# Router logits of a second expert stage carried through an attention, in a float32 transformer block on one core

## The chip, the cores and the metric

The kernel runs on one core of one Trainium2 chip. The metric is the device time of one execution in microseconds. Before the change it was 657.96 us as the median of three runs (657.86 to 658.0).

## The reference

The input x has 4 sequences of 1024 tokens with 256 features, in float32. The block is a sandwich of an expert stage, an attention and the same expert stage again, each behind a layer norm and each added to x:

```
x = x + 0.5 * moe(layernorm(x))
x = x + attention(layernorm(x))
x = x + 0.5 * moe(layernorm(x))

moe(x):  scores = x @ w_router.T                     # 8 experts
         weights = softmax over the two best scores, 0 elsewhere
         hidden = silu(x @ w_gate.T) * (x @ w_up.T)  # 8 experts x 96
         out = sum over experts of weight * hidden @ w_down

attention(x): Q = x @ WQ.T + bQ                      # 16 heads x 128
         K, V = x @ WK.T + bK, x @ WV.T + bV         # 4 groups x 128, repeated 4 times
         scores = Q K^T over all 2048 features at once, causal
         Z = softmax(scores) / sqrt(128) @ V
         out = Z @ proj
```

The attention has a single softmax over all heads' features together. So the weights can be folded: Q K^T needs only one 256x256 matrix A made of WQ and WK, and V @ proj needs only one 256x256 matrix B made of WV and proj.

## The kernel before

**Layout.** x lives in SBUF the whole time as 32 tiles of 128 tokens, 256 columns each. Every float32 matrix product is made of three products of halves: each operand is split into a high half (a copy in the type fp32r) and a low half (the difference), and high x high, high x low and low x high are summed in PSUM (split_terms, L81). ScalarE (ACT) makes the high halves, VectorE (DVE) the low ones, and GpSimd (POOL) some low ones.

**Expert stage (moe_phase, L322).** Four tiles are a chunk of 512 tokens, and there are 8 chunks. For a chunk, normalise (L226) scales the tokens, transposes (L267) turns them into x^T, and for each of 6 blocks of 128 hidden units PE (TensorE) makes a gate and an up product (product, L297, its matmuls at L304), ACT the silu (L494), DVE the product of the two (gate_up, L584), the weighing with the tokens' expert weights (weigh, L590), ACT the high half (hi, L498) and DVE the low half (low, L595). The down-projection (down, L727, its matmuls at L735) of a chunk runs during the next one: 4 tiles, each of 18 matmuls of 256 columns. DVE adds the result to x (residual, L598). The first gate may use a PSUM bank again when the silu two blocks before is done; up waits in the same way for gate_up.

**Router before.** While chunk c is worked on, the logits of chunk c+1 are made: logits (L279) multiplies the router's 16 columns (8 high, 8 low) with the 512 tokens of x^T in 4 matmuls (L284), logits_out (L158) copies the 16x512 result on ACT, logits_by_token (L288) transposes it in 4 small transposes (L293), and top_two (L240) on DVE sums the halves, finds the two best experts and makes their one-hot rows. pair_weights (L162) and token_weights (L135) make the weights of them on ACT and POOL, and weights_by_feature (L314) transposes these on PE in the next chunk. In PE's order the logits stand behind the products of block 2, and the transposes behind up of block 3. For chunk 0 of the second stage the same work stands in attention step 31.

**Fold (class Fold, L841).** In the last chunk of the first stage and behind it, ACT and POOL split wk, wq, wv, proj, bq and bv into halves (part_high, part_low), and PE makes with them (pe, L888, matmuls at L891) a row of biases and A, 36 matmuls of 258 columns, and a bias of V and B, 36 matmuls of 256 columns. Then come the transposes of attention's first four tiles (L827) and two of the last chunk's four down-projections; the other two come in the attention phase.

**Attention (attention_phase, L967).** 32 steps, one for each tile of 128 queries. In step g PE makes the values of tile g+1 (v, L1323, 6 matmuls of 258 columns, at L1294), transposes of a tile four ahead, transposes of the probabilities of step g-1 (L1360), in every second step the y of two tiles (L1311), the scores (L1346) and then values(g-1) (L1364, matmuls at L1373), the probabilities times the values for 1 to 8 key tiles. DVE takes the maximum (L1202), ACT the exponential (L1123) with the row's sum, DVE adds the result times the inverse of the sum to x (L1228). POOL makes the low half of the values (v_low, L1083). A shift that the maximum needs is carried as a 257th column of the values.

**What sets the order.** Each engine works through its own list in the order written out by hand; semaphores hold an instruction until what it needs is done, and everything behind it on its engine waits too. The loops of the second stage's middle chunks run on the engines.

## Time and profile before

| | |
|---|---|
| median of three runs | 657.96 us |
| profiled execution, its own time | 658.14 us |
| its span, first to last instruction | 656.3 us |
| PE busy | 648.9 us (99%), 4061 matmuls |
| DVE busy | 452.1 us (69%) |
| ACT busy | 242.9 us (37%) |
| POOL busy | 120.1 us (18%) |
| granted TensorE clock | 1.00 throughout |

The stages follow each other on PE: the first expert stage with the fold to about 240 us, the attention to about 427 us, the second expert stage to the end. Times are read in microseconds from the start of the span. A matmul's own duration (281 ns for 256 columns) is longer than the distance to the next one, since matmuls are pipelined; what PE's time consists of is the distance from start to start.

### The profile page before, as it was taken

How to read it: one execution, taken by the hardware profiler on the slowest of the kernel's cores; microseconds unless marked ns; L12 is line 12 of the kernel's file. 1: busy time of each engine (PE TensorE's matmuls, PEld its weight loads, DVE VectorE, ACT ScalarE, POOL GpSimd, SP SyncE). 2: the span in 40 equal slices, each digit the busy share in tenths (PEclk: the TensorE clock that was granted, in tenths of full speed). 3: DMA queues.
4: the chain of work that ended last, by engine and by line, in shares of the span. 5: the costliest groups of instructions: out<-in, count | busy, mean ns of one | idle time of the engine just before them, and what ended most of it. 6: DMA issues, size and time to landing. Idle time of an engine off the chain costs nothing.

```text
span 656.3 us, 11283 instructions
## 1 busy us (share of the span) xinstructions
PE 648.9 (99%) x4061; PEld 561.5 (86%) x4061; DVE 452.1 (69%) x1263; ACT 242.9 (37%) x519; POOL 120.1 (18%) x197
## 2 busy tenths in 40 slices
PE   9999999999999999999999999999999999999998
PEld 4787888978888898998998998888887978889788
DVE  5977686767747477876867867867676775866553
ACT  5424233332424334444445434353333232323321
POOL 1213040332103323321322302201011010110100
DMA  7380020000000000000000000000100000000001
GB/s 245 129 256 6 1 69 29 1 0 0 0 0 1 0 2 0 1 1 1 1 1 1 3 0 2 0 1 1 33 1 32 21 11 32 0 32 0 32 1 65
DMA packets 17019, 16.72 MB, mean 25 GB/s; under 512 B 1744, under 2 KB 16464, under 8 KB 16976
## 3 DMA queue, kind: packets, MB, share of 16 engines
q1 hardware_dynamic: 15600, 14.33, 6.8%
q10 hardware_dynamic: 1376, 1.84, 0.9%
q8 instruction: 25, 0.41, 0.3%
q14 instruction: 18, 0.15, 0.1%
HBM read 11.96 MB, written 4.19 MB: 25 GB/s over the span
## 4 chain that ended last, share of the span: by engine, by line
PE 92%; DVE 5%; ACT 1%; issue 1%; POOL 0%; ACTq 0%; DVEq 0%; POOLq 0%
PE s L304 38%; PE q L735 20%; PE s L1346 8%; PE q L1373 8%; PE s L1294 3%; PE q L1294 3%; PE q L1360 3%; PE q L284 2%; PE q L275 2%; PE s L774 1%; PE q L317 1%; PE s L891 1%; PE q L293 1%; DVE moe_gu L584 1%; DVE moe_hid L590 1%
## 5 line engine op out<-in xcount | busy, mean ns | idle before, releaser
L304 PE MATMUL s<-xt_hi,gu_hi 128*128 128x512 f32 x384 | 124.2, 404 | 0.0
L304 PE MATMUL s<-xt_lo,gu_hi 128*128 128x512 f32 x384 | 121.0, 395 | 0.1
L304 PE MATMUL s<-xt_hi,gu_lo 128*128 128x512 f32 x384 | 120.6, 395 | 0.0
L584 DVE TENSOR_TENSOR moe_gu<-moe_sg,s 128x512 f32<-128x512 f32 x96 | 65.7, 684 | 77.1 <-PE s L304 46.8
L498 ACT ACTIVATE moe_h_hi<-moe_hid 128x512 fp32r<-128x512 f32 x96 | 60.7, 632 | 155.2 <-DVE moe_hid L590 154.2
L735 PE MATMUL q<-dn_hi,moe_h_hi 128*128 128x256 f32 x384 | 110.0, 287 | 1.0 <-DVE moe_h_lo L595 0.8
L735 PE MATMUL q<-dn_hi,moe_h_lo 128*128 128x256 f32 x384 | 107.9, 281 | 0.0
L735 PE MATMUL q<-dn_lo,moe_h_hi 128*128 128x256 f32 x384 | 107.7, 281 | 0.0
L304 PEld LDWEIGHTS s<-xt_lo,gu_hi 128*128 128x128 f32 x384 | 72.0, 188 | 17.7 <-DVE xt_lo L237 0.4
L304 PEld LDWEIGHTS s<-xt_hi,gu_lo 128*128 128x128 f32 x384 | 72.0, 187 | 17.6
L304 PEld LDWEIGHTS s<-xt_hi,gu_hi 128*128 128x128 f32 x384 | 68.3, 188 | 15.4 <-issue 0.5
L494 ACT ACTIVATE moe_sg<-s 128x512 f32<-128x512 f32 x96 | 56.5, 589 | 51.7 <-PE s L304 50.5
L735 PEld LDWEIGHTS q<-dn_hi,moe_h_hi 128*128 128x128 f32 x384 | 72.4, 189 | 2.8 <-DVE moe_h_lo L595 1.7
L595 DVE TENSOR_TENSOR moe_h_lo<-moe_hid,moe_h_hi 128x512 fp32r<-128x512 f32 x96 | 69.2, 721 | 6.7 <-ACT moe_h_hi L498 5.1
L735 PEld LDWEIGHTS q<-dn_lo,moe_h_hi 128*128 128x128 f32 x384 | 72.5, 189 | 0.5
L735 PEld LDWEIGHTS q<-dn_hi,moe_h_lo 128*128 128x128 f32 x384 | 72.3, 188 | 0.0
L590 DVE TENSOR_TENSOR moe_hid<-moe_gu,q 128x512 f32<-128x512 f32 x96 | 65.4, 682 | 3.9 <-PE q L317 0.5
L600 DVE TENSOR_TENSOR x<-q,x 128x256 f32<-128x256 f32 (+1 forms) x64 | 27.0, 423 | 45.9 <-PE q L735 45.9
L1373 PE MATMUL q<-att_v_hi,att_pt_hi 128*128 128x256 f32 x144 | 43.1, 300 | 0.8 <-DVE att_pt_lo L1217 0.3
L1123 ACT ACTIVATE att_prob<-s,att_bias 128x128 f32<-128x128 f32 (+7 forms) x32 | 23.8, 742 | 52.3 <-DVE att_bias L1209 52.3
L1373 PE MATMUL q<-att_v_hi,att_pt_lo 128*128 128x256 f32 x144 | 40.6, 282 | 0.0
L1373 PE MATMUL q<-att_v_lo,att_pt_hi 128*128 128x256 f32 x144 | 40.6, 282 | 0.0
(203 smaller groups left out, 1060.2 us busy)
## 6 DMA issues: line engine op xcount, KB each, us to landing
x<-in_x SPq DMA_DIRECT2D x7, 512.0 KB, 3.6
out<-x SPq DMA_DIRECT2D x7, 512.0 KB, 2.9
moe_raw_gu<-in_wq SPq DMA_DIRECT2D x3, 512.0 KB, 8.0
moe_raw_gu<-in_proj SPq DMA_DIRECT2D x3, 512.0 KB, 5.9
wq_proj<-in_w_down SPq DMA_DIRECT2D x1, 768.0 KB, 10.9
moe_raw_gu<-in_w_gate ACTq DMA_DIRECT2D x1, 640.0 KB, 7.1
moe_raw_gu<-in_w_up ACTq DMA_DIRECT2D x1, 640.0 KB, 9.1
wk<-in_wk SPq DMA_DIRECT2D x1, 512.0 KB, 3.9
```

What stands on the lines that cost most here:

```text
L304: last = self.nc.tensor.matmul(out, self.w[a][:, k, block_of], b[:, par, k, :], start=i == 0, stop=i == len(terms) - 1)
L494: nc.scalar.activation(sg[:, fb % 2, :], gate_ps[fb % 2], ACT.Silu).then_inc(silu_done, 1)
L498: nc.scalar.activation(h_hi[:, par, fb, :], hid[:, fb % 2, :], ACT.Copy).then_inc(hi_done, 1)
L584: nc.vector.tensor_tensor(gu[:, fb % 2, :], sg[:, fb % 2, :], up_ps[fb % 2], ALU.mult).then_inc(gu_done, 1)
L590: nc.vector.tensor_tensor(hid[:, fb % 2, :], gu[:, fb % 2, :], wb_ps, ALU.mult).then_inc(hid_done, 1)
L595: nc.vector.tensor_tensor(h_lo[:, par, fb, :], hid[:, fb % 2, :], as_f32(h_hi[:, par, fb, :]), ALU.subtract).then_inc(lo_done, 1)
L600: nc.vector.tensor_tensor(x[:, c * CT + k, :], dn_ps[k % 2][:, 0:D], x[:, c * CT + k, :], ALU.add).then_inc(dn_free, 1)
L735: last = nc.tensor.matmul(dn_ps[t % 2][:, 0:D], a[:, par, fb, t * P:(t + 1) * P], w[b][:, fb, :], start=i == 0, stop=i == len(terms) - 1)
L1123: nc.scalar.activation(prob[:, g % 2, 0:n], s_ps[g % 2][:, 0:n], ACT.Exp, bias=bias[:, g % 2:g % 2 + 1], accum_out=total[:, g % 2:g % 2 + ...
L1294: last = nc.tensor.matmul(out, a, b, start=n == 0, stop=n == len(pairs) - 1)
L1346: nc.tensor.matmul(s_ps[g % 2][:, c0:c0 + width], q, keys, start=m == 0, stop=False, skip_group_check=True)
L1373: last = nc.tensor.matmul(pv_ps, p[:, k, :], w[:, slot, :], start=k + m == 0, stop=k == i and m == 2)
```

## The change

The logits of the second expert stage are linear in what the attention adds to x, up to the layer norm's scale. The change makes use of that:

- The router's weights are centred (their mean over the 256 features is taken off), so that the layer norm's mean drops out. Where the logits are then needed, they are x times the centred router, times the token's 1/std.
- x gets 8 further columns in SBUF (264 in place of 256, XW) that hold x times the centred router.
- Those of the residual part come from v(): the fold's matrix B gets 8 columns with the centred router itself, so that v() gives the normalised x times it, in 8 columns behind the values. POOL multiplies them by the token's std (carry_logits) and writes them to x's columns.
- Those of the attention's output come from values(): the fold multiplies proj by the centred router (proj_by_router), puts the result beside proj, and the values get 8 columns of it. residual adds 264 columns in place of 256.
- The shift's column moves to 272, and v() has 274 columns in place of 258.
- In the second stage, normalise multiplies the carried columns by 1/std on DVE, and top_two starts from them. logits, logits_out, logits_by_token and the sum of halves are gone there, and in attention step 31. The wait for the low half of x^T that logits had is kept as a wait of its own.
- The last chunk of the first stage gets the work for the router: its sum over the features by 2 matmuls with ones (router_sum), its centring and halves on DVE and ACT, 8 transposes of the folded proj, their halves on ACT and DVE, 16 matmuls of 16 columns, and a sum of halves on DVE. For this the splitting of wv is moved behind these.
- The first transposes of the attention use other banks, one of the last chunk's down-projections stands before the attention phase in place of two, three in it, and the fold waits for the chunk's last weighing ahead of the bias of V.

The core of the diff:

```diff
+XW = D + E
@@ normalise, top_two
+        if self.carried is not None:
+            self.nc.vector.tensor_tensor(buf["lg"][:, :, :], self.carried[:, bass.ds(c * CT, CT), :],
+                                         buf["rstd"][:, :].rearrange("p (k o) -> p k o", o=1).broadcast_to([P, CT, E]),
+                                         ALU.mult).then_inc(self.lg_done, 1)
...
+        else:
+            dve.wait_ge(self.lg_done, c + 1)
+            nc.vector.memset(buf["spare2"][:, :], 0.0)
@@ moe_phase, ACT
                 if last and fold is not None:
-                    fold.part_high(act, "wv", [(att_in, 16 * 9), (up_made, FB * (CHUNKS - 1))])
-                    fold.part_high(act, "bv", [])
+                    fold.router_high(act)
+                    for k in range(KD):
+                        fold.proj_t_high(act, k, misc_ps)
+                    fold.part_high(act, "bv", [(att_in, 16 * 9)])
                     fold.part_high(act, "bq", [(bq_folded, R - 1)])
                     fold.part_high(act, "wk", [(wk_ready, 2), (dn_made, CT * (CHUNKS - 1))])
                     fold.part_high(act, "wq", [(folded, R - 1)])
                 silu(c, 2)
-                if not last:
+                if not last and prep.carried is None:
                     prep.logits_out(act, c + 1, misc_ps)
...
                 silu(c, 4)
                 if not last:
                     prep.pair_weights(act, c + 1)
+                elif fold is not None:
+                    fold.part_high(act, "wv", [(att_in, 16 * 9), (fold.proj_r_made, 1)])
+                    fold.part_high(act, "proj_r", [(fold.proj_r_done, 1)])
@@ moe_phase, DVE
+                    if last and fold is not None and k == 0:
+                        fold.router_centred(dve, misc_ps)
+                    if last and fold is not None and k == 2:
+                        fold.proj_t_low(dve, 0, misc_ps)
...
+                if last and fold is not None:
+                    fold.proj_t_low(dve, 1, misc_ps)
@@ moe_phase, PE
                         down(c - 1, 1 - par, t)
+                    if last and fold is not None:
+                        if t == 0:
+                            fold.router_sum(pe, misc_ps, w["rt"])
+                        elif t % 2:
+                            fold.proj_transposes(pe, t // 2, misc_ps, ident)
...
                 hidden(c, par, 2)
-                if not last:
+                if not last and prep.carried is not None:
+                    pe.wait_ge(prep.xt_lo_done, KD * (c + 2))
+                elif not last:
                     prep.logits(pe, c + 1, 1 - par, misc_ps)
+                elif fold is not None:
+                    fold.proj_by_router(pe, misc_ps)
@@ Fold
+    def proj_by_router(self, pe, bank):
+        pe.wait_ge(self.proj_t_lo_done, KD)
+        pe.wait_ge(self.router_lo_done, 1)
+        terms = [(k, t) for t in (self.proj_t_hi, self.proj_t_lo) for k in range(KD)]
+        for g in range(NG):
+            for i, (k, t) in enumerate(terms):
+                last = self.nc.tensor.matmul(bank[:, g * 2 * E:(g + 1) * 2 * E], t[:, k, g * P:(g + 1) * P],
+                                             self.rc_t[:, k, :], start=i == 0, stop=i == len(terms) - 1)
@@ attention_phase, POOL
+            def carry_logits(t):
...
+                scale = std[:, t % 2:t % 2 + 1]
+                nc.gpsimd.tensor_tensor(scale, squared, inverse_, ALU.mult).then_inc(std_done, 1)
+                pool.wait_ge(std_done, t + 1)
+                pool.wait_ge(v_f_done, t + 1)
+                nc.gpsimd.tensor_tensor(xs[:, t, D:XW], v_f[:, t % 2, XW:SHIFT], scale.broadcast_to([P, E]), ALU.mult)
+
             def v_low(t):
+                carry_logits(t)
@@ attention_phase, PE
             for g in range(STEPS):
-                if g == STEPS - 1:
-                    prep.logits(pe, 0, 0, prep_bank)
...
-                if g == STEPS - 1:
-                    prep.logits_by_token(pe, 0, prep_bank)
...
+            pe.wait_ge(prep.xt_lo_done, KD)
             prep.first_gate(pe, s_ps[0][:, 0:CN])
```

## Rows read from the trace of the kernel before

**Rows 1.** the page: busy time of each engine (us, share of the span), and the chain that ended last

```profile
PE 648.9 (99%) x4061; PEld 561.5 (86%) x4061; DVE 452.1 (69%) x1263; ACT 242.9 (37%) x519; POOL 120.1 (18%) x197
...
PE 92%; DVE 5%; ACT 1%; issue 1%; POOL 0%; ACTq 0%; DVEq 0%; POOLq 0%
```

**Rows 2.** waits of PE: engine, line, waited for, us in total, times, longest

```profile
PE q L1360 <- ACT att_prob L1123: 1.0, 1, 1.0
PE q L735 <- DVE moe_h_lo L595: 0.8, 1, 0.8
```

**Rows 3.** timeline of PE, a steady chunk of the second stage: start, us, engine, line, shapes, count

```profile
497.10 0.63 PE L284 MATMUL q<-xt_hi,rt 128*16 128x512 f32 x2
...
498.02 0.63 PE L304 MATMUL s<-xt_hi,gu_hi 128*128 128x512 f32 x2
...
500.36 0.63 PE L304 MATMUL s<-xt_hi,gu_lo 128*128 128x512 f32 x2
...
501.83 0.62 PE L304 MATMUL s<-xt_lo,gu_hi 128*128 128x512 f32 x2
```

**Rows 4.** timelines of PE and ACT, attention step 31

```profile
419.79 0.63 PE L284 MATMUL q<-xt_hi,rt 128*16 128x512 f32 x2
...
420.73 0.93 PE L1360 MATMUL q<-ident,att_prob 128*128 128x128 f32 x7
...
420.13 0.19 ACT L1123 ACTIVATION_READ_ACCUMULATOR att_prob<-s,att_bias 128x1 f32 x1
```

**Rows 5.** timelines of DVE and PE, chunks 0 and 1 of the second stage

```profile
447.31 0.22 DVE L247 TENSOR_REDUCE lg<-q 128x32 f32<-128x64 f32 x1
...
455.48 0.68 DVE L595 TENSOR_TENSOR moe_h_lo<-moe_hid,moe_h_hi 128x512 fp32r<-128x512 f32 x1
...
456.81 0.28 PE L735 MATMUL q<-dn_hi,moe_h_hi 128*128 128x256 f32 x1
```

**Rows 6.** timelines of DVE and PE, a steady chunk's end

```profile
511.09 0.69 DVE L595 TENSOR_TENSOR moe_h_lo<-moe_hid,moe_h_hi 128x512 fp32r<-128x512 f32 x1
...
512.99 0.28 PE L735 MATMUL q<-dn_hi,moe_h_hi 128*128 128x256 f32 x1
```

**Rows 7.** groups of instructions of PE, one of the three forms of values()

```profile
L1373 PE MATMUL q<-att_v_hi,att_pt_hi 128*128 128x256 f32 x144 | 43.1, 300 | 0.8 <-DVE att_pt_lo L1217 0.3
```

**Rows 8.** timeline of PE, the fold and the first v() and y()

```profile
227.62 0.28 PE L891 MATMUL q<-moe_h_hi,bq_hi 128*128 128x258 f32 x1
...
231.92 0.28 PE L891 MATMUL s<-proj_hi,bv_hi 128*128 128x256 f32 x1
...
236.01 0.61 PE L827 MATMUL q<-ident,xn 128*128 128x128 f32 x4
...
241.11 0.41 PE L1294 MATMUL q<-b_hi,xt_hi 128*128 128x258 f32 x2
...
241.84 0.40 PE L1294 MATMUL s<-xt_hi,a_hi 128*128 128x256 f32 x2
...
243.26 0.28 PE L735 MATMUL q<-dn_hi,moe_h_hi 128*128 128x256 f32 x1
```

**Rows 9.** timeline of PE, eight transposes and what follows

```profile
428.87 1.03 PE L1360 MATMUL q<-ident,att_prob 128*128 128x128 f32 x8
...
430.20 0.63 PE L304 MATMUL s<-xt_lo,gu_hi 128*128 128x512 f32 x2
```

**Rows 10.** timelines of DVE and PE, handover to the attention

```profile
234.46 1.38 DVE L231 TENSOR_SCALAR xn<-x,mv,rstd 128x256 f32<-128x256 f32 x4 [1.42 <-POOL rstd L132]
...
238.28 0.68 DVE L705 TENSOR_TENSOR xt_lo<-q,xt_hi 128x512 fp32r<-128x512 f32 x1
...
239.00 0.28 PE L735 MATMUL q<-dn_hi,moe_h_hi 128*128 128x256 f32 x1
```

**Rows 11.** timelines of POOL and DVE, last chunk of the first stage

```profile
204.79 2.39 POOL L886 TENSOR_TENSOR proj_lo<-wq_proj,proj_hi 128x1024 fp32r<-128x1024 f32 x1 [4.04 <-ACT proj_hi L881]
...
205.83 1.89 DVE L595 TENSOR_TENSOR moe_h_lo<-moe_hid,moe_h_hi 128x512 fp32r<-128x512 f32 x1
```

More of the change, by code:

```diff
@@ L319, in weights_by_feature, with moe_phase @@
         return last
-def moe_phase(nc, block, name, x, consts, w, banks, prep, warm, load=None, store=None, fold=None, after=None):
+def moe_phase(nc, outer, block, name, x, consts, w, banks, prep, warm, load=None, store=None, fold=None, after=None):
     put_off = fold is None
@@ L361, in moe_phase @@
             raw_rt = sb("raw_rt", [P, KD, E])
+            fold.router_in(raw_rt, (xt_hi, xt_lo), sb)
             x_in = prep.x_in
@@ L466, in _ @@
                         add_head_group(1, 2)
+                        pool.wait_ge(folded, 2 * (R - 1))
+                        nc.gpsimd.memset(as_f32(fold.ones), 1.0).then_inc(fold.ones_set, 1)
             prep.token_weights(pool, CHUNKS - 1, wb_made)
             if load is not None:
-                for n in ("proj", "wv", "bv", "bq", "wk", "wq"):
+                for n in ("proj", "bv", "bq", "wk", "wq", "wv", "proj_r"):
                     fold.part_low(pool, n)
@@ L832, in _ @@
                     down(CHUNKS - 2, 0, t)
-            if fold is not None:
-                pe.wait_ge(fold.row_read, 1)
-            for t in range(len(halves) if fold is not None else CT):
+            for t in range(1 if fold is not None else CT):
                 down(CHUNKS - 1, 1, t)
@@ L874, in raw, with halves, router_in @@
             return self.aw[n][:, 0, :].rearrange("p (g o) -> p g o", o=1)
+        if n == "proj_r":
+            return self.proj_r[:, :, :]
         return self.aw[n][:, :, :]
+    def halves(self, n):
+        hi, lo = self.parts[n]
+        return (hi[:, :, 0:D], lo[:, :, 0:D]) if n == "proj" else (hi[:, :, :], lo[:, :, :])
+    def router_in(self, raw_rt, xt, sb):
+        self.proj_t_hi, self.proj_t_lo = (t[:, 0, :, :] for t in xt)
+        ones = sb("ones", [P, P], F32R)
+        self.ones = ones[:, :]
+        self.raw_rt = raw_rt
+        self.sum_r, self.rc = sb("sum_r", [P, E]), sb("rc", [P, KD, E])
+        self.rc_t = sb("rc_t", [P, KD, 2 * E], F32R)
@@ new lines, in router_high, with proj_transposes @@
+    def router_high(self, act):
+        act.wait_ge(self.centred, 2)
+        self.nc.scalar.activation(self.rc_t[:, :, 0:E], self.rc[:, :, :], ACT.Copy).then_inc(self.router_hi_done, 1)
+    def proj_transposes(self, pe, k, bank, ident):
+        if k == 0:
+            pe.wait_ge(self.centred, 1)
+        need(pe, self.proj_t_lo_done, k)
+        for g in range(NG):
+            last = self.nc.tensor.transpose(bank[:, g * P:(g + 1) * P], self.aw["proj"][:, g, k * P:(k + 1) * P], ident[:, :])
+        last.then_inc(self.proj_t_made, 1)
@@ L909, in pe @@
         last.then_inc(self.made, 1)
[L910 removed]
+        for gates_and_ups_read in used[2]:
+            pe.wait_ge(*gates_and_ups_read)
+        for n in ("bv", "proj", "wv", "proj_r"):
             pe.wait_ge(self.part_lo[n], 1)
@@ L930, in act @@
             copy(self.a_hi[:, m, :], a_ps[m][:, 0:D], ACT.Copy)
-            last = copy(self.b_f[:, m, D:D + 1], a_ps[m][:, D:D + 1], ACT.Copy)
+            last = copy(self.b_f[:, m, self.SHIFT:self.SHIFT + 1], a_ps[m][:, D:D + 1], ACT.Copy)
         last.then_inc(self.high, 1)
@@ L934, in act @@
         for m in range(KD):
-            last = copy(self.b_f[:, m, 0:D], b_ps[m], ACT.Copy, scale=HS ** -0.5)
+            last = copy(self.b_f[:, m, 0:XW], b_ps[m], ACT.Copy, scale=HS ** -0.5)
         last.then_inc(self.high, 1)
```

168 lines of the change are left out of this document (113 added, 55 removed).

## The prediction

> **What bounds the kernel now.** I read the busy times first. [rows 1] TensorE (PE) is busy 99% of the span and the chain that ended last is 92% PE. The table of waits comes second: PE has two sizeable ones behind its own work, 1.0 us on an exponential and 0.8 us on a low half of the hidden units [rows 2]. So time is saved only where PE issues less, and lost wherever PE issues more or a chain on VectorE (DVE), ScalarE (ACT) or GpSimd (POOL) is left too late. Each edit is therefore priced in PE's distance from start to start, not in its busy time, which overlaps.
>
> **What goes: the second stage's logits.** In a steady chunk four 128x512 matmuls of L284 take 498.02 - 497.10 = 0.92 us. Around the four small transposes of L293, two pairs of products and the transposes take 501.83 - 500.36 = 1.47 us; the ten matmuls from 498.02 to 500.36 pace at 0.234 us, so two pairs are 0.93 and the transposes cost 0.54 us [rows 3]. Together 1.46 us, in chunks 0 to 6 of the second stage: 10.2 us. Chunk 0's own logits stand in attention step 31: 0.94 + 0.54 = 1.48 us.
>
> Not all of that comes back. Step 31's four matmuls start at 419.79, and behind them stand the transposes of step 30's probabilities, which need the exponential that ends at 420.13 + 0.19 = 420.32 [rows 4]. With about 0.1 us for the signal PE would wait some 0.6 us, a little less (0.07) because the values in front of it get wider. So step 31 gives 0.9 us. DVE's top-two work now runs on carried logits; in step 31 it delays the next maximum by about 0.3 us, which the first gate's 1.4 us of matmuls covers.
>
> The other place is chunk 0 of the second stage. From L247's reduce at 447.31 to the last low half at 455.48 (0.68 us, done 456.16) DVE and ACT follow each other without waiting for PE, and the down-projection that needs that half starts at 456.81 [rows 5]. PE arrives 1.46 us earlier, at 455.35. The chain gets shorter only by the removed reduce and its settling (about 0.26 us), so it is done near 455.9, plus a 0.06 us signal. A new PE stall of 0.6 us is next. In steady chunks the same chain starts from a product that PE has just ended (up(c,3)) and moves with it by 0.92 us; its low half is done at 511.09 + 0.69 = 511.78 and the down-projection starts at 512.99 [rows 6]. Slack 1.2 us; PE's later gain of 0.54 takes from it and the shorter chain gives back 0.26, so 0.9 us is left and nothing waits. The product that scales the carried columns (a 128x32 DVE operation per chunk, about 0.2 us) sits ahead of the normalisation in DVE's slack. The wait on the low half of x^T that the logits made stays, in the same place.
>
> **What comes: wider matmuls.** v() has 32 x 6 matmuls whose width goes from 258 to 274, values() has 3 x 144 = 432 [rows 7] from 256 to 264, the fold 36 from 256 to 264. A column costs (0.234 - 0.118) / 256 = 0.45 ns, 0.118 being the pace of the twelve 256-wide y matmuls from 241.84 to 243.26 [rows 8]. That is 192 x 16 x 0.45 = 1.4, 432 x 8 x 0.45 = 1.6 and 0.1: 3.1 us, of which 0.1 vanishes in the 1.0 us wait of step 29 [rows 2]. Low end: 0, because the 256-wide pace itself varies by place between 0.1136 (36 matmuls, 231.92 to 236.01) and 0.118, more than 8 columns cost. High end: the 258-wide matmuls pace at 4.30 / 36 = 0.1194 in the fold and at 0.73 / 6 = 0.122 in v(), 3.4 to 5.8 ns over 256 for two columns [rows 8]. As a step paid once by each matmul that leaves 256 that is 468 x 3.4 to 5.8 = 1.6 to 2.7 us more; as a slope of 1.7 ns a column it is 11.6 us. I take 0.45, since 512 against 256 is the longest lever.
>
> **What comes: the router's weights, in the last chunk of the first stage.** PE issues 2 matmuls (sum of the router), 8 transposes and 16 matmuls of 16 columns, each behind a load of 128x128. Eight such transposes take 430.20 - 428.87 - 0.467 = 0.86 us, 0.108 each, paced by their loads [rows 9]. So 0.22 + 0.88 (two groups of four, 0.44 each) + 1.75 = 2.85 us. High end by L293's 0.135 each: 3.5; low end 2.0, if the 16 columns let PE run on.
>
> Waits there: ACT first has to copy the router and two halves of proj^T before wk and wq, with silu(2) behind them: 1.7 us later than now, of which 1.1 is PE's own extra work ahead of the second copy (0.22 + 0.88) and 0.6 the copy. PE needs silu(2) only at gate(4), two products and the router matmuls later. wv's copy waits for proj_by_router, with hi(4) and silu(5) behind it; by then that group is 4 us old. On DVE the centring waits for ACT 0.3 us ahead of a residual, which PE needs one down-projection later. proj_by_router needs the second low half of proj^T; I place it at 219.0 on today's clock and PE at 220.3 after gate and up 2. All covered; without cover each costs its own 0.3 to 1.7 us. The memset of ones falls where POOL idles.
>
> **The handover to attention.** Everything shifts by 2.9 us. The first transposes follow on the fold at 236.01 while their input, started at 234.46 for 1.38 us, is done at 235.84: slack 0.1 [rows 10]. The fold is 0.1 longer, so this holds. The fold's new wait for the last weighing (its v bias now uses the bank of the weights) comes 4.3 us of matmuls (231.92 - 227.62) after the last product, and DVE ends that weighing about 2.3 us after it; the second transposes' wait for row_read may cost 0.05. Then PE has only one down-projection (to 239.00) instead of two before v(0), which needs the low half that DVE ends at 238.28 + 0.68 = 238.96 [rows 10]. DVE now has a memset, a copy and wider operands ahead of it (0.2 us): a stall of 0.2, with 0 and 0.5 as its ends. v(0) and y(0), 2.1 us, cover the second half; the three remaining down-projections come behind, and attention's own statistics start earlier. POOL gets two small operations ahead of each v_low (0.2 us each), beside ACT's copy that v_low waits for anyway: nothing.
>
> **Sum.** -10.2 - 0.9 + 0.6 (chunk 0) + 3.0 + 2.85 + 0.2 = -4.45 us. The profiled execution took 658.14 us (span 656.3 and 1.8 around it), so 653.7; the median is 0.2 lower: 653.6.
>
> **Rivals.**
> 1. A stall at the handover. POOL's subtraction of proj and DVE's low half overlap today: POOL from 204.79 for 2.39 us, DVE's 0.69 us operation took 1.89 [rows 11] and PE lost the 0.8 us of rows 2. The subtraction of wv (as long as that of proj) moves from an idle place to the last products; by my placing it starts 0.3 us after a low half has begun. If it starts first, DVE is held up to 2.4 us, about 2 of which reach the first transposes: 655.7. For it: the narrow margin. Against: ACT's queue puts wv's copy behind silu(4). The Trainium skill ("SBUF — State Buffer", Terms, shared port pair) has VectorE and GpSimd take an exclusive lock for a whole instruction, which would also put the loser behind here; the row agrees.
> 2. The DVE-ACT chain becomes the bound in all seven chunks, 0.6 us in each as in chunk 0, where I see 0.9 us of slack: 3.6 us more, 657.2.
> 3. Slower: columns beyond 256 are dear. Without the columns the sum is -7.5 us over 6816 column-matmuls, so the change turns slower from 1.1 ns a column. At 1.7 ns it is 653.6 + 8.5 = 662. For it: the 258-wide rows. Against: 512-wide ones. As a step only, 655.7.
> 4. Columns free or small matmuls cheap: 3.1 + 0.8 less at most, say 651.5.
>
> **Chances.** Forecast (652.6 to 654.8) 0.62; rival 1 or the step of rival 3, 0.15; rival 2, 0.09; rival 3 as a slope 0.05; rival 4, 0.09. Range 652.0 to 656.6. A measurement here tells 0.2%, 1.3 us, from no change: faster 0.88, same 0.07, slower 0.05.
>
> **What would show it.** L284 and L293 halved in count; PE start to start 1.46 us shorter per steady chunk; a PE wait on moe_h_lo near 0.6 us in chunk 0 and on att_prob near 0.6 us in step 31; values at 0.122 us a matmul, v() at 0.128 or less; the 16 router matmuls in 1.75 us. PE waits on xn or on xt_lo above 0.5 us at the handover would prove rival 1, waits on moe_h_lo in every chunk rival 2.

## The result and the profile after

The changed kernel takes 650.37 us (median of 4, 650.07 to 650.71) against 657.98 (657.86 to 658.02) for the kernel before beside it: a ratio of 0.9884, 95% interval 0.9872 to 0.9895. That is 7.6 us less. The forecast was 4.4 us less, 653.6, with 652.0 as the low end of its range; the direction was right, the size was not. The profiled execution took 650.07 us, its span is 648.3.

From the page of the changed kernel (busy time and share of the span; the chain that ended last), to be held against [rows 1]:

```profile
PE 639.7 (99%) x4023; PEld 559.0 (86%) x4023; DVE 454.5 (70%) x1271; ACT 239.4 (37%) x515; POOL 132.8 (20%) x263
...
PE 90%; DVE 5%; ACT 1%; DMA 1%; issue 1%; ACTq 0%; DVEq 0%
```

PE is still busy 99% of the span. Its waits in the changed kernel (engine, line, waited for, us in total, times, longest), against [rows 2]:

```profile
PE q L1504 <- ACT att_prob L1269: 1.4, 2, 1.0
PE s L816 <- POOL warm_ones L436: 1.3, 1, 1.3
PE q L768 <- DVE moe_h_lo L619: 1.2, 2, 0.8
PE q L309 <- ACT lg_t L167: 0.4, 1, 0.4
PE q L1517 <- DVE att_pt_lo L1361: 0.3, 1, 0.3
PE q L1452 <- DVE att_xn L1319: 0.2, 1, 0.2
```

Two waits are new where the prediction put them: a second one on att_prob (step 31) and a second one on moe_h_lo (chunk 0 of the second stage). The 0.4 on lg_t is in the opening and is not the change's: the kernel before with 1024 unused bytes behind x (below) has 0.8 there, the changed kernel with a narrower v() 1.4, and several kernels of either kind have none. PE's first transposes of logits, behind it, start at 14.07 before and at 13.91 after. There is no wait on xt_lo at the handover.

Where the time went is read at points that both kernels have: PE's start of the fold, of v(1) and of the second stage's first gate. Changed kernel, timeline of PE:

```profile
229.28 0.28 PE L1016 MATMUL q<-moe_h_hi,bq_hi 128*128 128x258 f32 x1
...
249.51 0.41 PE L1438 MATMUL q<-b_hi,xt_hi 128*128 128x274 f32 x2
...
429.88 0.40 PE L320 MATMUL s<-xt_hi,gu_hi 128*128 128x512 f32 x1
```

The kernel before has the first at 227.62 [rows 8], and the other two here:

```profile
247.53 0.40 PE L1294 MATMUL q<-b_hi,xt_hi 128*128 128x258 f32 x2
...
427.46 0.40 PE L304 MATMUL s<-xt_hi,gu_hi 128*128 128x512 f32 x1
```

| stretch | before | after | difference | forecast |
|---|---|---|---|---|
| start to the fold | 227.62 | 229.28 | +1.66 | +2.85 |
| fold to v(1) | 19.91 | 20.23 | +0.32 | +0.33 |
| v(1) to the first gate | 179.93 | 180.37 | +0.44 | +1.95 |
| first gate to the end of the span | 228.84 | 218.42 | -10.42 | -9.6 |
| span | 656.3 | 648.3 | -8.0 | -4.45 |

So the changed kernel is 3.5 us faster than forecast, spread over three of the four stretches. Nothing that the change does in the first stretch could make it faster; that was the first thing to explain.

### The profile page after: what moved, and what is told of

It reads as the page before. It is cut to its first block, busy times and chain, and to the rows that moved or that the text cites. A ratio compares the mean times of both kernels' runs of the same rounds, so it can differ in the third digit from the quotient of the medians.

```text
span 648.3 us, 11295 instructions
## 1 busy us (share of the span) xinstructions
PE 639.7 (99%) x4023; PEld 559.0 (86%) x4023; DVE 454.5 (70%) x1271; ACT 239.4 (37%) x515; POOL 132.8 (20%) x263
## 4 chain that ended last, share of the span: by engine, by line
PE 90%; DVE 5%; ACT 1%; DMA 1%; issue 1%; ACTq 0%; DVEq 0%
PE s L320 38%; PE q L768 20%; PE q L1517 8%; PE s L1490 7%; PE s L1438 3%; PE q L1438 3%; PE q L1504 3%; PE q L291 2%; DMA moe_raw_gu<-in_w_up 1%; PE q L300 1%; PE q L333 1%; DVE moe_gu L608 1%; DVE moe_hid L614 1%; DVE moe_h_lo L619 1%; PE s L1016 1%
## 5 line engine op out<-in xcount | busy, mean ns | idle before, releaser
L768 PE MATMUL q<-dn_hi,moe_h_hi 128*128 128x256 f32 x384 | 109.5, 285 | 1.5 <-DVE moe_h_lo L619 1.2
L768 PE MATMUL q<-dn_hi,moe_h_lo 128*128 128x256 f32 x384 | 106.9, 278 | 0.0
L768 PE MATMUL q<-dn_lo,moe_h_hi 128*128 128x256 f32 x384 | 106.9, 278 | 0.0
L768 PEld LDWEIGHTS q<-dn_hi,moe_h_hi 128*128 128x128 f32 x384 | 72.1, 188 | 3.7 <-DVE moe_h_lo L619 1.8
L768 PEld LDWEIGHTS q<-dn_lo,moe_h_hi 128*128 128x128 f32 x384 | 72.2, 188 | 0.5
L768 PEld LDWEIGHTS q<-dn_hi,moe_h_lo 128*128 128x128 f32 x384 | 72.0, 188 | 0.0
L1517 PE MATMUL q<-att_v_hi,att_pt_hi 128*128 128x264 f32 x144 | 43.5, 302 | 1.0 <-DVE att_pt_lo L1361 0.3
L1517 PE MATMUL q<-att_v_lo,att_pt_hi 128*128 128x264 f32 x144 | 41.0, 285 | 0.0
L1517 PE MATMUL q<-att_v_hi,att_pt_lo 128*128 128x264 f32 x144 | 40.8, 283 | 0.0
```

The lines of the kernel that those rows point to most:

```text
L768: last = nc.tensor.matmul(dn_ps[t % 2][:, 0:D], a[:, par, fb, t * P:(t + 1) * P], w[b][:, fb, :], start=i == 0, stop=i == len(terms) - 1)
L1517: last = nc.tensor.matmul(pv_ps, p[:, k, :], w[:, slot, :], start=k + m == 0, stop=k == i and m == 2)
```

## The experiments

**Something unchanged runs at another pace.** The down-projections (L735, L768 after) are the same matmuls in both kernels, 128x256, 18 to a tile of tokens. The first and the last row here bound one tile, the matmul that opens it and the product behind it, in the first stage. Kernel before, timeline of PE:

```profile
157.83 0.37 PE L735 MATMUL q<-dn_hi,moe_h_hi 128*128 128x256 f32 x1
...
160.05 0.39 PE L304 MATMUL s<-xt_hi,gu_hi 128*128 128x512 f32 x1
```

Changed kernel:

```profile
157.10 0.36 PE L768 MATMUL q<-dn_hi,moe_h_hi 128*128 128x256 f32 x1
...
159.23 0.40 PE L320 MATMUL s<-xt_hi,gu_hi 128*128 128x512 f32 x1
```

2.22 against 2.13 us. Taken over the matmul rows inside a tile (start to start, the tile's ends left out), a tile of the kernel before paces at 118.3 ns, its single distances jumping between 115 and 123. In the changed kernel a tile goes in one of two ways: 113.3 ns without any scatter (10 of 27 tiles of the first stage from 40 us on, 10 of 32 of the second), or 117.7. Means 116.1 and 116.4 ns.

The change makes x wider by 32 bytes a tile, 1024 bytes per partition in all, and widens v's and proj's operands. Everything allocated behind them moves. "Distance" below is the start address of the matmul's weight operand (the hidden halves, h_hi and h_lo) less that of its moving operand (dn_hi, dn_lo), modulo 256 bytes. It was 96 before and is 192 after. The experiments with unused bytes change nothing else; each pad is this edit, with n = bytes / 4:

```diff
         fold = Fold(nc, aw, banks, sb, sem)
+        sb("pad", [P, n])
```

> The kernel before with one unused tensor of 32 bytes per partition placed ahead of the two MoE phases' buffers; nothing else. The hidden halves h_hi and h_lo, from which every down-projection loads its weights, then start at 163776 and 188352 instead of 163744 and 188320 in each partition, so both begin on a multiple of 64 bytes, as they do in the changed kernel. Theory 1 (part of the time that I missed is a faster pace of the unchanged 256-wide down-projection matmuls, and that pace hangs on where their operands lie): some 2 us faster than before, 656.0, with the down-projections of both stages at 113 to 115 ns instead of 117 to 118. Theory 2 (the pace hangs on what stands around those matmuls in time, not on where the operands lie): 658.0, within 0.5. Theory 3 (the pace differs from run to run): the traces of this and of the next two kernels show it, independent of the pad.

Measured: 658.16 us, ratio 1.0004 (0.9994 to 1.0013). Tiles at 118.7 ns. Being a multiple of 64 is not it.

> The kernel before with two unused tensors, 1024 bytes per partition behind x and 864 ahead of the MoE phases' buffers. All the MoE weights, x's transposes and the hidden halves then lie at exactly the addresses of the changed kernel. Theory 1 (addresses set the pace): 655.5 to 656.5, and the down-projections at the same paces as after the change (about 113 ns in tiles 1 and 2 of a chunk of stage 2, 116.6 and 117.7 around them). Theory 2 (neighbours in time set it): 658.0, within 0.5, with the paces of the kernel before.

The second pad, `sb("pad_x", [P, 256])`, stands behind x. Measured: 656.26 us, ratio 0.9975 (0.9965 to 0.9985). Tiles at 117.0 ns, 5 and 6 of them at 113.3. So with not one instruction altered the kernel before gains 1.6 us from where its tensors lie.

> The changed kernel with one unused tensor of 32 bytes per partition ahead of the MoE phases' buffers, so that h_hi and h_lo start 32 bytes past a multiple of 64, as they did before. Theory 1: 652.0 to 652.5, the down-projections back at 117 to 118 ns. Theory 2: 650.4, within 0.5.

Measured: 651.11 us (0.9897 of the kernel before, 0.9880 to 0.9913), tiles at 116.9 ns, none at 113.3: some 0.7 us, less than half of what theory 1 said.

> The kernel before with 96 unused bytes per partition ahead of the MoE phases' buffers: h_hi starts at 163840, a multiple of 256 as in the changed kernel, and the down-projection weights stay where they were (75072). With 32 bytes nothing changed (658.16, inner pace of a down-projection tile 118.6 ns), with 1024 bytes behind x and 864 here it was 656.26 (117.0 ns). Theory P (the position of the hidden halves modulo 256 bytes sets the pace): 656.3, tiles at 113.3 or 117.7 ns as in that kernel. Theory Q (the position of the down-projection weights, or of both to each other, sets it): 658.0 and 118 to 119 ns.

Measured: 656.38 us, ratio 0.9975 (0.9965 to 0.9985), tiles at 116.8 and 117.0 ns. Theory P as worded holds, 96 bytes are enough.

> The kernel before with 1024 unused bytes per partition behind x and nothing ahead of the MoE phases: everything behind x lies 1024 bytes higher, so each address keeps its position modulo 1024; the down-projection weights start at 76096, where the changed kernel has them, h_hi at 164768. Theory P (the hidden halves' position modulo 256 bytes, here 160 as before): 658.0, 118.3 ns. Theory Q (the weights' own address): 656.3, 117.0 ns or less. Theory R (only the sum of both shifts does it): 658.0 here and with the 96 bytes.

Measured: 658.21 us, ratio 1.0001 (0.9992 to 1.0011), 118.5 and 118.3 ns. A shift of both operands by a multiple of 256 does nothing: Q and R fall.

> The changed kernel with 160 unused bytes per partition ahead of the MoE phases' buffers: h_hi at 165792, 160 past a multiple of 256, the position it had before the change; the down-projection weights stay at 76096 (64 past such a multiple, as always). Theory P (the hidden halves' position modulo 256 sets the pace of the down-projections, and the change moved it by chance from 160 to 0): this is the change without its accident of layout, 650.4 + 1.7 = 652.1, tiles at 118.3 ns and none at 113.3. Rival (the good position helps only in the kernel before, or the changed kernel's pace has another source): 650.4 to 651.1, as with 32 bytes.

Measured: 652.60 us (0.9913; 0.9897 to 0.9930), 118.3 and 118.6 ns, no tile at 113.3.

> The changed kernel with 160 unused bytes per partition behind x: h_hi at 165792 as in the kernel with 160 bytes ahead of the MoE phases, but the down-projection weights move by the same 160 bytes to 76256 (224 past a multiple of 256). Theory P (only the hidden halves' own position counts): 652.1 and 118.3 ns. Theory S (what counts is the position of the hidden halves and the weights to each other, the two operands of one matmul): 650.4, with tiles at 113.3 and 117.7 ns as in the changed kernel.

Here the pad of 160 bytes stands behind x. Measured: 650.46 us (0.9885; 0.9868 to 0.9901), 116.5 and 116.4 ns, 8 and 10 tiles at 113.3: the changed kernel's own time. P falls in its wording and S stands: h_hi lies at 165792 in this kernel and in the one before it, and only the distance to the weights of the down-projection differs. The same tile as above, with 160 bytes ahead of the MoE phases:

```profile
157.97 0.37 PE L768 MATMUL q<-dn_hi,moe_h_hi 128*128 128x256 f32 x1
...
160.19 0.39 PE L320 MATMUL s<-xt_hi,gu_hi 128*128 128x512 f32 x1
```

and with 160 bytes behind x:

```profile
157.12 0.36 PE L768 MATMUL q<-dn_hi,moe_h_hi 128*128 128x256 f32 x1
...
159.25 0.40 PE L320 MATMUL s<-xt_hi,gu_hi 128*128 128x512 f32 x1
```

2.22 us, the tile of the kernel before, against 2.13, that of the changed one.

> The changed kernel with 64 unused bytes ahead of the MoE phases: h_hi 64 past a multiple of 256, the same position as the down-projection weights have. Known so far, mean inner pace of a tile by that position: 0: 116.1 to 117.0 ns, 32: 116.9, 160: 118.3, 192: 118.65. If the pace follows the position smoothly, 64 lies at 116.5 to 117.5 and the time at 650.8 to 651.5; if equal positions of both operands matter, it is either the best (113.3 throughout, 648.5) or the worst (over 119, 653).

Measured: 654.24 us (0.9939; 0.9923 to 0.9956), 119.6 and 119.7 ns, each single distance 120 in most of a tile. Not smooth, and the worst so far. Tiles 1 and 2 of the same chunk, 36 matmuls, the transpose behind them as the second row:

```profile
153.69 0.36 PE L768 MATMUL q<-dn_hi,moe_h_hi 128*128 128x256 f32 x1
...
158.08 0.60 PE L291 MATMUL q<-ident,xn 128*128 128x128 f32 x4
```

> The changed kernel with 128 unused bytes ahead of the MoE phases: h_hi 128 past a multiple of 256. If the pace follows the position smoothly between 32 (116.9 ns) and 160 (118.3), about 118 ns and 651.5 to 652; if only a multiple of 128 is wanted, as at 0, 650.4 with tiles at 113.3.

Measured: 648.46 us (0.9852; 0.9835 to 0.9868), 21 of 27 and 29 of 32 tiles at 113.3, means 114.3 and 113.8 ns. The same two tiles:

```profile
152.49 0.37 PE L768 MATMUL q<-dn_hi,moe_h_hi 128*128 128x256 f32 x1
...
156.67 0.60 PE L291 MATMUL q<-ident,xn 128*128 128x128 f32 x4
```

4.39 us at distance 0, 4.18 at distance 64.

> The changed kernel with 96 unused bytes ahead of the MoE phases: the down-projections' weight operand stands 32 bytes past the moving one modulo 256. By that distance the mean inner pace of a tile was so far 0: 119.6 ns, 64: 114, 96: 118.3, 128: 118.65, 192: 116 to 117, 224: 116.9. If good distances are multiples of 64 other than 0 and 128, 32 is a jittery one like 96: 118 ns and 652. If the pace falls evenly from 0 to 64, 117 ns and 651. If 64 is only the edge of a good stretch, 113.3 throughout and 648.0.

Measured: 652.93 us (0.9925; 0.9909 to 0.9942), 118.3 ns. The 160 of the last expectation below gave 119.9. The whole map:

| distance (bytes, mod 256) | pace in a tile, stage 1 / 2 (ns) | tiles at 113.3 | kernels and time (us) |
|---|---|---|---|
| 0 | 119.6 / 119.7 | 0 | changed + 64: 654.24 |
| 32 | 118.3 / 118.3 | 0 | changed + 96: 652.93 |
| 64 | 114.3 / 113.8 | 50 of 59 | changed + 128: 648.46 |
| 96 | 118.3 / 118.3 | 0 | before: 658.0; changed + 160: 652.60 (118.3 / 118.6) |
| 128 | 118.7 / 118.7 | 0 | before + 32: 658.16 |
| 160 | 119.9 / 119.9 | 0 | changed + 224, step 31's logits back: 654.68 |
| 192 | 116.1 to 117.0 | 11 to 20 of 59 | before + 96: 656.38; changed: 650.37 |
| 224 | 116.9 / 116.9 | 0 | changed + 32: 651.11 |

**Does the rule reach the other matmuls?** It would be worth most in the 1152 gate and up matmuls, and it could be the cause in the attention. In the next four kernels a helper pads ahead of a tensor up to a given position modulo 256:

```diff
+def at(nc, sb, n, r):
+    gap = (r - (nc.sbuf_base + 31) // 32 * 32) % 256
+    if gap:
+        sb(f"at_{n}", [P, gap // 4])
...
+        at(nc, sb, "x", 64)
         buf = prep_buffers(sb)
         fold = Fold(nc, aw, banks, sb, sem)
+        at(nc, sb, "h", 128)
```

> The changed kernel with unused bytes so that in every gate and up matmul the weight operand (gu_hi, gu_lo) starts 64 bytes past the moving operand (xt_hi, xt_lo) modulo 256, and the same for the hidden halves against the down-projection weights; the rest of the attention's operands fall where they fall. Before and after the change the gates and ups stood at 224. Rule under test, from the down-projections (difference weights less moving operand modulo 256: 0 119.6 ns, 64 114, 96 118.3, 128 118.65, 192 116 to 117, 224 116.9): it holds for the 512-wide matmuls too. Their inner pace is 233.3 ns with a 230, 234, 235 pattern; twice 113.3 would be 226.7. If the rule holds: 648.5 (with the hidden halves at 64) - 1152 x 6.6 ns = 640.9. If 512-wide matmuls are long enough to hide whatever it is: 648.0 to 648.5.

Measured: 648.25 us (0.9851; 0.9835 to 0.9868). Gates and ups pace at 233.3 ns, as in every one of these kernels (233.1 to 233.4). The rule does nothing for the 512-wide ones; only the down-projections are a little better (113.8 and 113.5, 55 of 59 tiles at 113.3).

> The changed kernel with the hidden halves 64 bytes past the down-projection weights as in the 648.46 us run, and with the attention's operands placed by the same rule: slots of the values 1280 bytes apart at 0, the transposed probabilities at 64, xt at 96 in all three places, y's and the scores' weights at 160, v's moving operand at 32. Gates and ups stay at 224. If the rule holds for 256- to 274-wide matmuls of the attention: values 121.7 to 117 ns (432 x 4.8 = 2.1 us), v 127.5 to 121 (192 x 6.5 = 1.2), y 116.9 to 113.3 (0.7), some of it given back in waits for the exponentials, which were already seen to grow when v or the values got cheaper: 648.5 - 3 = 645.5, between 644.5 and 646.5. If the miss in the attention stage has nothing to do with placement: 648.0 to 648.5.

Measured: 648.24 us (0.9850; 0.9833 to 0.9866). values() 121.7 to 121.0 ns, y 116.0 to 115.4, but v 127.3 to 129.1; the attention stretch is 180.15 us against 180.37. Nothing of the 3 us. (The step was read from the down-projections; 264- and 274-wide matmuls with other neighbours don't follow it.)

> Both placements together (x transposed at 0, gates, ups, y, scores at 64, v's moving operand at 192, values at 0 and probabilities at 64, hidden halves at 128 against 64). If the rule holds throughout: 648.5 - 7.6 - 3 = 638; the chunk in stage 2 may by then wait for VectorE and ScalarE (whose chain does not get shorter), which would leave 639 to 642.

Measured: 648.37 us (0.9850; 0.9833 to 0.9866). All four kernels at distance 64 lie within 0.2 us of each other; one pad of 128 bytes gives all there is.

> The kernel before the change with the same placement of all operands. It tells what the change itself is worth when neither kernel has a better or worse layout by accident. By the terms of the prediction, without the layout: removed matmuls -10.2 - 0.9, added +0.4, +3.0, +2.85, so the kernel with the change is 4.5 to 6 us faster than this one (from the sized runs: 658.0 against 652.6 with the hidden halves at the same distance of 96 in both is 5.4). This one then 643.5 to 644.5 if the changed one is 638 to 639.

Measured: 652.85 us (0.9918; 0.9902 to 0.9935), 114.1 and 114.2 ns, gates 233.2. In this kernel the 256-wide values() came to 117.1 ns from 119.2 and the attention is 0.9 us shorter, where the 264-wide ones didn't gain. The kernel before with this placement, PE at v(1) and at the second stage's first gate:

```profile
245.59 0.28 PE L1307 MATMUL q<-b_hi,xt_hi 128*128 128x258 f32 x1
...
424.60 0.39 PE L310 MATMUL s<-xt_hi,gu_hi 128*128 128x512 f32 x1
```

The changed kernel with it:

```profile
249.19 0.29 PE L1451 MATMUL q<-b_hi,xt_hi 128*128 128x274 f32 x1
...
429.57 0.39 PE L326 MATMUL s<-xt_hi,gu_hi 128*128 128x512 f32 x1
```

The attention stretch is 179.01 and 180.38 us: 1.37 more with the change, where the table above has 0.44. So a part of that small growth is again where operands lie: this placement makes the old kernel's attention 0.9 us shorter and the changed one's not. With the same placement the change takes 4.5 us off (652.85 to 648.37); with distance 96 in both, 5.4 by the medians of 658.03 and 652.60 (5.7 by the ratio 0.9913, 4.6 to 6.8 by its interval); with 192 in both, 6.0 (656.38 to 650.37, from different sets of runs).

**The attention: are the columns cheap, or hidden?**

```diff
-                    for m, (p, w) in enumerate(split_terms(pt_hi, pt_lo, v_hi, v_lo)):
-                        last = nc.tensor.matmul(pv_ps, p[:, k, :], w[:, slot, :], ...
+                        last = nc.tensor.matmul(pv_ps[:, 0:D], p[:, k, :], w[:, slot, 0:D], ...
```

> The changed kernel with the 432 matmuls of values() 256 columns wide instead of 264, and the residual on those 256 columns; buffers and strides stay as they are, so the carried logits miss the attention's share. The forecast priced a column at 0.45 ns: 8 x 0.45 ns x 432 = 1.56 us, 650.4 - 1.55 = 648.85 (theory A). If wider matmuls cost less than the prediction had it, and that is the miss of the attention stage (theory B): 649.4 or more, a step of at most 2.3 ns in the group of values() where theory A has 3.6.

Measured: 649.63 us (0.9869; 0.9852 to 0.9885). values() came from 121.7 to 118.3 ns, 0.43 ns a column, theory A's price. The stretch from v(1) to the first gate, however, got only 0.77 us shorter (180.37 to 179.60), not 1.56.

```diff
-                pairs = [(a[four][:, k, cols], w[:, k, :])
+                pairs = [(a[four][:, k, cols], w[:, k, 16:VW])
...
-                group(v_ps[:, 0:VW], pairs).then_inc(v_made, 1)
+                group(v_ps[:, 16:VW], pairs).then_inc(v_made, 1)
```

> The changed kernel with the 192 matmuls of v() 258 columns wide instead of 274 (columns 16 to 273, so what the values get in columns 0 to 15 is left over from the bank's earlier use). By the forecast's 0.45 ns for a column: 192 x 16 x 0.45 = 1.4 us, 649.0 (theory A). If the columns are cheaper (theory B), 649.7 or more. Columns at 0.45 ns in both this kernel and the one with narrow values would leave the missing 1.5 us of the attention stage to the unchanged matmuls beside them (y(), scores(), transposes) and to the waits of step 31.

Measured: 650.10 us (0.9879; 0.9862 to 0.9895). v() came from 127.3 to 119.7 ns, 0.47 ns a column, theory A again; the stretch got 0.53 us shorter (to 179.84), not 1.4. So the columns cost what was forecast, and each of the two kernels gives back only half of their price or less. Where some of it goes shows in a step behind a short one. PE and ACT, kernel before (the scores of the step are done; v, one pair of transposes and the transposes of the probabilities follow, and these need the exponential, whose last part is the accumulate row):

```profile
299.44 0.41 PE L1294 MATMUL q<-b_hi,xt_hi 128*128 128x258 f32 x2
...
300.17 0.38 PE L1308 MATMUL s<-ident,att_xn 128*128 128x128 f32 x2
300.37 0.19 ACT L1123 ACTIVATION_READ_ACCUMULATOR att_prob<-s,att_bias 128x1 f32 x1
...
300.62 0.44 PE L1360 MATMUL q<-ident,att_prob 128*128 128x128 f32 x2
```

The changed kernel:

```profile
301.77 0.41 PE L1438 MATMUL q<-b_hi,xt_hi 128*128 128x274 f32 x2
...
302.53 0.38 PE L1452 MATMUL s<-ident,att_xn 128*128 128x128 f32 x2
302.69 0.19 ACT L1269 ACTIVATION_READ_ACCUMULATOR att_prob<-s,att_bias 128x1 f32 x1
...
302.94 0.44 PE L1504 MATMUL q<-ident,att_prob 128*128 128x128 f32 x2
```

The changed kernel with narrow v():

```profile
302.10 0.40 PE L1438 MATMUL q<-b_hi,xt_hi 128*128 128x258 f32 x2
...
302.83 0.38 PE L1452 MATMUL s<-ident,att_xn 128*128 128x128 f32 x2
303.02 0.19 ACT L1269 ACTIVATION_READ_ACCUMULATOR att_prob<-s,att_bias 128x1 f32 x1
...
303.27 0.33 PE L1504 MATMUL q<-ident,att_prob 128*128 128x128 f32 x1
```

From v's first matmul to the probabilities' transposes it is 1.18, 1.17 and 1.17 us: wide or narrow, the start is 0.06 us behind the exponential's end (300.56, 302.88, 303.21). Two transposes alone would take 0.22 and leave PE ready at 300.39, 302.75 and 303.05, so PE waits 0.23, 0.19 and 0.22. The table of waits lists none of these, since the last matmul's own duration covers most of the gap (in the kernel before the pair lasts until 300.17 + 0.38 = 300.55, and the next starts at 300.62); they are seen only from start to start. In the kernel before 15 of 31 steps have such a gap ahead of those transposes or the pair before them. Added up, the three kinds of distance (v to the probabilities' transposes, v to the pair, the pair to the probabilities' transposes) took 9.29 us before and 8.86 after, although an ordinary one behind v grew by 8 ns with v's last matmul (0.24 us in all); so 0.66 us of widening vanished there, about 0.5 of it directly ahead of the probabilities' transposes. With narrow v() or narrow values() the sum is back at 9.29. With the same placement in both kernels it goes from 9.29 to 8.73.

**The two sized waits and the removed group.**

```diff
                 if not last and prep.carried is not None:
-                    pe.wait_ge(prep.xt_lo_done, KD * (c + 2))
+                    prep.logits(pe, c + 1, 1 - par, misc_ps)
```

> The changed kernel with the four logits matmuls of the next chunk put back in each of stage 2's seven chunks, at their old place ahead of gate 3, with a result that nothing reads (28 matmuls, no copy and no small transposes). By the prediction's row the group costs 0.92 us each: 650.4 + 7 x 0.92 = 656.8 (theory A). If part of the miss is that removing this group also quickened what stood around it (theory B), more than that comes back: 657.5 or more. If the group was partly hidden (theory C), 655 or less.

Measured: 656.62 us (0.9979; 0.9969 to 0.9989), and 6.3 us more in the second stage by the trace. 7 x 0.93 = 6.5, less the stall of chunk 0, which is gone (0.58 us from start to start; the table of waits has moe_h_lo with 0.8 once), is 5.9. The rest fits the pace: with the group back only 2 of 32 tiles run at 113.3, at the same distance of 192, and the mean goes from 116.4 to 117.5 ns, 0.6 us over 576 matmuls. So what stands around the tiles also chooses between the two ways, where the distance allows both.

> The changed kernel with the four logits matmuls of stage 2's first chunk put back at the start of the attention's last step (result unread), and with 224 unused bytes ahead of the MoE phases (distance 160 between the down-projections' operands), which acts only on the two MoE stages; the two are read in stretches of the trace of their own. Step 31: the changed kernel waits 0.39 us there for the exponentials ahead of the probabilities' transposes, so of the 0.94 us only 0.55 should lengthen the attention stage (v(1) to the first gate 180.4 to 180.95); if nothing is hidden, 181.3. Distance 160: by the jittery series about 117 to 118.5 ns in a tile and stage 2 at 216 to 216.8 us; if it mirrors 64 (the other odd multiple is 192 with 116 to 117), 114 to 116 and 214.3 to 215.5.

Measured: 654.68 us (0.9949; 0.9932 to 0.9965). Distance 160 gave 119.9 ns, as bad as 0. Step 31 of this kernel, from the last of the values to the scores' start:

```profile
425.03 0.28 PE L1517 MATMUL q<-att_v_hi,att_pt_lo 128*128 128x264 f32 x1
425.14 0.62 PE L300 MATMUL q<-xt_hi,rt 128*16 128x512 f32 x2
...
426.06 0.93 PE L1504 MATMUL q<-ident,att_prob 128*128 128x128 f32 x7
```

The same place in the changed kernel, with the exponential that ends at 423.54:

```profile
422.44 1.01 ACT L1269 ACTIVATE att_prob<-s,att_bias 128x896 f32<-128x896 f32 x1 [2.89 <-DVE att_bias L1353]
...
422.93 0.28 PE L1517 MATMUL q<-att_v_hi,att_pt_lo 128*128 128x264 f32 x1
423.35 0.19 ACT L1269 ACTIVATION_READ_ACCUMULATOR att_prob<-s,att_bias 128x1 f32 x1
...
423.60 0.98 PE L1504 MATMUL q<-ident,att_prob 128*128 128x128 f32 x7 [0.39 <-ACT att_prob L1269]
```

1.03 us against 0.67: 0.36 of the 0.92 us group count, the rest, 0.56, stands in place of the wait. The table's 0.39 leaves out what the last matmul's duration covers: from start to start it is 0.67 less an ordinary 0.12, 0.55 us, and 0.53 to 0.6 was forecast. The mechanism and the size of this term are shown. The stretch from v(1) to the first gate took 180.97 us, 0.60 more than in the changed kernel; the 0.24 beyond this place stand in other matmuls of the stretch, 0.23 of it in y's.

## Why the prediction missed

**What failed, first: an assumption that had no line in the sum.** The prediction took every unchanged matmul at its old pace. It named that pace as varying by place (0.1136 to 0.118 us for 256 columns) and used this only for the low end of the column's price. It did not ask what a wider x does to the addresses behind it. The 1152 down-projection matmuls of both stages got faster by some 2 ns each (118.3 to 116.1 and 116.4), 2.3 us in all. The pad of 96 bytes, which gives the kernel before the distance of the changed one, is worth 1.4 ns each (118.3 to 116.9) and 1.6 us in all (0.25% of 658.1) and puts its fold at 226.90 in place of 227.62, its second stage at 228.04 in place of 228.84. Taken the other way, the changed kernel loses 2.2 us with the old distance of 96 (650.37 to 652.60). It then starts its fold at 230.67, 3.05 us later than the kernel before, and 0.20 of this is the opening (its first transposes of logits start at 14.27, those of the kernel before at 14.07); the prediction had 2.85. That term, the router's weights, was right. One part of it as it stands in the changed kernel:

```profile
219.10 0.28 PE L992 MATMUL q<-moe_rc_t,xt_hi 128*128 128x16 f32 x2
...
220.80 0.71 PE L320 MATMUL s<-xt_hi,gu_hi 128*128 128x512 f32 x2
```

16 matmuls in 1.70 us where 1.75 was forecast. 0.16 us of the first stretch's difference is the opening (14.07 against 13.91), which varies from kernel to kernel in both directions.

**Second: the step "3.0 us for wider matmuls, of which 0.1 vanishes".** The price of a column was right: 0.47 and 0.43 ns against 0.45. What was mis-sized is how much of it reaches the end: the stretch grew by 0.44 us, and the forecast had 1.95. Two things stand in place of the missing 1.5. The gaps took up 0.66, most of it in waits for the exponentials; the prediction read [rows 2] as the list of all waits there, and that list leaves out a wait that the last matmul's duration covers. The rest is the pace of matmuls that the prediction held fixed. The 256-wide values() of the kernel before ran at 119.2 ns and the narrowed ones of the changed kernel at 118.3, 0.9 x 432 = 0.4 us; faster transposes of probabilities, scores and y make up the remaining 0.4. With the same placement in both kernels the stretch grows by 1.37, the gaps take up 0.8 (9.29 to 8.73, and the 0.24 of v's last matmul), and 0.6 is all that is missing. So about half of this miss is the first error over again. Which operand's place makes which of these matmuls faster stays open: the rule of the down-projections moved the 256-wide values() by 2.1 ns and not the 264-wide ones.

**Third, the second stage.** -10.42 against -9.6. 0.8 of it is the pace again. At equal distance the stage gives -9.6 (192 in both) and -9.2 (96 in both). L293's transposes are down to the first stage's, as forecast:

```profile
L309 PE MATMUL q<-ident,lg_t x32: 207/208/232, 13.9 to 193.9; 16*128 16x16 f32 x32
```

The stall of chunk 0 came as forecast. The last pair of products ahead of it starts at 457.46 and the down-projection at 458.51, 1.05 us where such a pair takes 0.47 (456.99 to 457.46): a stall of 0.58, forecast 0.6, of which the table counts 0.43.

```profile
457.46 0.62 PE L320 MATMUL s<-xt_hi,gu_lo 128*128 128x512 f32 x2
...
457.69 0.69 DVE L619 TENSOR_TENSOR moe_h_lo<-moe_hid,moe_h_hi 128x512 fp32r<-128x512 f32 x1
...
458.51 0.38 PE L768 MATMUL q<-dn_hi,moe_h_hi 128*128 128x256 f32 x1 [0.43 <-DVE moe_h_lo L619]
```

**The handover.** +0.32 against +0.33, but not with the forecast's parts: the stall of 0.2 ahead of v(0) did not come, since the low half ended 0.06 us before v(0) was due, and the fold took 0.25 more instead of 0.13. In the changed kernel's timeline the first three rows are POOL's subtraction of wv and DVE beside it, the last two the low half and v(0):

```profile
227.63 0.69 DVE L619 TENSOR_TENSOR moe_h_lo<-moe_hid,moe_h_hi 128x512 fp32r<-128x512 f32 x1
...
228.02 2.56 POOL L1011 TENSOR_TENSOR xt_lo<-wv,xt_hi 128x1024 fp32r<-128x1024 f32 x1 [4.94 <-ACT xt_hi L1006]
...
228.23 0.68 DVE L614 TENSOR_TENSOR moe_hid<-moe_gu,q 128x512 f32<-128x512 f32 x1
...
240.17 0.68 DVE L737 TENSOR_TENSOR xt_lo<-s,xt_hi 128x512 fp32r<-128x512 f32 x1
...
240.91 0.51 PE L1438 MATMUL q<-b_hi,xt_hi 128*128 128x274 f32 x2
```

**The rivals.** Rival 1 did not happen, by the order that the prediction named: the low half began 0.39 us before POOL, and DVE's operations kept their 0.69 and 0.68 us, while POOL's took 2.56 where the same size took 2.39 in [rows 11]. The one that started while POOL was at work has one operand in PSUM. The Trainium skill ("SBUF — State Buffer", Who interferes with whom, and Terms) lets DVE and GpSimd exclude each other only over the shared port pair, whoever starts first keeping it; these rows agree and [rows 11] show the other order. Rival 2 shows in no steady chunk: there is no third wait on moe_h_lo, and from the last product to the down-projection it is 0.23 us in each, as before. Rival 3's slope of 1.7 ns and its step are excluded by the two narrowed kernels: going from 264 to 256 gave 3.4 ns, what eight columns cost at 0.43. Rival 4 (651.5) came nearest, with the wrong reason: the columns cost their price on PE, some of it fell into gaps, and the rest of the difference is the pace of unchanged matmuls.

**The range.** It held bounds for each added and removed term and none for what stays. It reached 1.6 us below the forecast; the attention's 1.5 us alone or the down-projections' pace alone would have ended inside it or near its edge, as the changed kernel with distance 96 does at 652.60. The 4.5 us between the two kernels with the same placement is the forecast's 4.45, partly by luck: by stretches it is +3.15, +0.45, +1.37 and -9.6 where the forecast has +2.85, +0.33, +1.95 and -9.6, so misses of both signs cancel.

## What to carry to other kernels

When a change resizes a tensor, everything allocated behind it moves, and an unchanged matmul may change its pace: before explaining a difference, pad the kernel before to the addresses of the changed one, and the changed one back. Price what is added to PE not by its columns alone but by the distance from start to start ahead of each dependent group: a table of waits leaves out what the last matmul's own duration covers, here 0.2 us a time. Here one unused tensor of 128 bytes per partition in the changed kernel gives 648.46 us, 0.3% below it and 1.5% below the kernel before; it is a placement found by trying, to be tried again wherever the sizes change.

## What the runs showed of the hardware

128x256 fp32r matmuls with a new 128x128 weight load each ran at 113.3 ns without scatter or at 116 to 120 ns with a fixed pattern, and the distance modulo 256 bytes between the weights' and the moving operand's start in SBUF chose: 64 best, 192 mixed, 0 and 160 worst, 5% between the ends. Moving both together by 160 or by 1024 bytes changed nothing. That the period is 256 bytes and not 512 rests on one pair: the kernel before with 96 bytes (163840 less 75072) and the changed kernel (165632 less 76096) lie at 192 and 448 modulo 512 and pace at 117.0 and 116.4 ns. The Trainium skill ("SBUF — State Buffer", Operand start alignment) asks for a start at a multiple of the element size and says of that rule: "This is about legality, not speed". All kernels here keep it; for these matmuls the position within that freedom was worth 5.8 us (654.24 against 648.46). 512-wide matmuls stayed at 233.1 to 233.4 ns at distances 224 and 64 alike. What in the engine or the memory does this is not shown by these runs, nor why at 192 some tiles run in one way and some in the other; that neighbours play a part is shown by the kernel with its logits back (10 of 32 fast tiles to 2).
